# Reordering the returned Q on ScalarE, and scaling K on ScalarE, in a cross-attention and mixture-of-experts kernel

### Which function is being tuned?

```python
def rmsnorm(x, g, eps=EPS):
    var = jnp.mean(jnp.square(x), axis=-1, keepdims=True)
    return x * jax.lax.rsqrt(var + eps) * g
scale = 1.0 / np.sqrt(D)
q = (hidden_states @ Wq).reshape(B, Sq, H, D)
k = (encoder_hidden_states @ Wk).reshape(B, Skv, H, D)
v = (encoder_hidden_states @ Wv).reshape(B, Skv, H, D)
q = rmsnorm(q, gq)
k = rmsnorm(k, gk)
scores = jnp.einsum('bqhd,bkhd->bhqk', q, k) * scale
attn = jax.nn.softmax(scores, axis=-1)
out = jnp.einsum('bhqk,bkhd->bqhd', attn, v)
out = out.reshape(B, Sq, H * D)
return out @ Wo
...
x = x + _L0_xattn_ref(_layernorm(x, axis=-1), ctx_1024, ...)
x = x + _L0_ffn_ref(_layernorm(x, axis=-1), L0_ffn_router_w, L0_ffn_w1, L0_ffn_w2)
```

### What does the change do?

Q's block transpose writes head-major blocks instead of interleaving four heads, the DMA brings them into `q_parts`, and ScalarE copies them into `qT` with each head's 128 columns next to each other, multiplying by gq*gk, which is now one number per partition. The scores wait for that copy. K gets only its row factor, in four ScalarE activations out of PSUM; the GpSimd product and the VectorE product are gone. `qT` has one buffer instead of two. Two semaphores for the softmax's maximum become one, and a part of the routing waits for one more count.

```diff
-            q_blocks, qT = sb("q_blocks", [P, 2, 4, 32, 4]), sb("qT", [P, 2, 4, 32, 4])
-            k_blocks, kT = sb("k_blocks", [P, 2, 4, 4, 32]), sb("kT", [P, 2, 4, 4, 32])
+            q_blocks, k_blocks = (sb(f"{n}_blocks", [P, 2, 4, 4, 32]) for n in "qk")
+            q_parts, kT = (sb(n, [P, 2, 4, 4, 32]) for n in ("q_parts", "kT"))
+            qT = sb("qT", [P, 4, 4, 32])
...
-                            wait(pe, q_here[m.s], (m.before + 1) * 64)
+                            wait(pe, q_packed, u - 1)
                             wait(pe, k_here[m.s], (m.before + 1) * 64)
                             wait(pe, exp_done, u - 2)
                             for h in range(4):
                                 mm = pe.matmul(ps_s[:, h * P:(h + 1) * P].rearrange("p (i r) -> p i r", i=4),
-                                               qT[:, m.s, :, :, h].rearrange("p i r -> p (i r)"),
+                                               qT[:, h, :, :].rearrange("p i r -> p (i r)"),
                                                kT[:, m.s, :, h, :], start=True, stop=True)
...
+                        if there(u, 2):
+
+                            m = Quad(it, n - 2)
+                            wait(act, q_here[m.s], (m.before + 1) * 64)
+                            wait(act, s_mm, u - 2)
+                            nc.scalar.activation(qT.rearrange("p h i r -> p i h r"), q_parts[:, m.s, :, :, :], ACT.Copy,
+                                                 scale=gqk[:, 2:3]).then_inc(q_packed, 1)
                         if there(u):
                             wait(act, k_mm, u + 1)
...
+                            wait(act, norm_step, (u + 1) * NORM)
+                            wait(act, k_turned, u)
+                            for h in range(4):
+                                c = slice(h * P, (h + 1) * P)
+                                ins = nc.scalar.activation(k_sb[:, c], ps_k[:, c], ACT.Copy, scale=rs[:, h:h + 1])
+                            ins.then_inc(k_scaled, 1)
                             wait(act, v_mm, u + 1)
...
-                            turn(ps_q[:, :], m, q_blocks[:, m.s, :, :, :].rearrange("p j r h -> p h j r"), q_sent
+                            turn(ps_q[:, :], m, q_blocks[:, m.s, :, :, :].rearrange("p j h r -> p h j r"), q_sent
...
-                            wait(dve, k_factor, u + 1)
-                            nc.vector.tensor_tensor(k_sb[:, :], ps_k[:, :], k_sb[:, :], ALU.mult
-                                                    ).then_inc(k_scaled, 1)
                             wait(dve, k_scaled, u + 1)
...
-                            pool.wait_ge(norm_step, (u + 1) * NORM)
-                            wait(pool, k_turned, u)
-                            nc.gpsimd.tensor_tensor(
-                                heads4(k_sb[:, :]), over_heads(rs[:, 0:4]),
-                                g_rows[:, 2:3, :].broadcast_to([P, 4, P]), ALU.mult).then_inc(k_factor, 1)
```

More of the change, by code:

```diff
@@ L230, in build @@
             ln1, ln2 = (sb(n, [P, 9]) for n in ("ln1", "ln2"))
-            g_rows = sb("g_rows", [P, 3, P])
+            gqk = sb("gqk", [P, 4])
             logits = sb("logits", [P, E])
@@ L290, in _ @@
                         dve.wait_ge(g_in, 32)
-                        nc.vector.tensor_tensor(g_rows[:, 2, :], g_rows[:, 0, :], g_rows[:, 1, :], ALU.mult
-                                                ).then_inc(setup_done, 1)
+                        nc.vector.tensor_tensor(gqk[:, 2:3], gqk[:, 0:1], gqk[:, 1:2], ALU.mult).then_inc(setup_done, 1)
                     @block.sync
@@ L296, in _ @@
                         for i, g in enumerate((gq, gk)):
-                            sp.dma_start(g_rows[:, i, :], g.rearrange("(o d) -> o d", o=1).broadcast_to([P, D])
-                                         ).then_inc(g_in, 16)
+                            sp.dma_start(gqk[:, i:i + 1], g.rearrange("(p o) -> p o", o=1)).then_inc(g_in, 16)
             TG = iota_t.shape[1]
@@ L457, in attention_pass @@
                     "k_sq q_sq v_out rs_ln rs_guess exp_done pt_out o_hi")
-                k_turned, q_turned, k_factor = sems("k_turned q_turned k_factor")
+                k_turned, q_turned, q_packed = sems("k_turned q_turned q_packed")
                 q_sent, k_sent = sems("q_sent k_sent")
                 q_here, k_here = (sems(f"{n}0 {n}1") for n in ("q_here", "k_here"))
-                norm_step, max_done, bias_done, k_scaled, rden_done, o_lo = sems(
-                    "norm_step max_done bias_done k_scaled rden_done o_lo")
+                norm_step, max_step, k_scaled, rden_done, o_lo = sems(
+                    "norm_step max_step k_scaled rden_done o_lo")
                 y_added, = sems("y_added")
@@ L625, in unit @@
                         if there(u, 1):
-                            fetch(Quad(it, n - 1), q_moved, q_sent, qT, q_here)
+                            fetch(Quad(it, n - 1), q_moved, q_sent, q_parts, q_here)
                         if there(u):
@@ L821, in unit @@
                         if there(u, 2):
-                            wait(act, bias_done, u - 1)
+                            wait(act, max_step, (u - 1) * 2)
                             wait(act, pt_mm, u - 2)
@@ L904, in logits_of @@
                     def logits_of(q, part):
-                        if part == 4:
+                        if part in (2, 4):
                             dve.wait_ge(logits_done, q.b * len(LOGITS) + part)
@@ L1009, in unit @@
                             wait(dve, s_mm, u - 1)
-                            nc.vector.tensor_reduce(smax[:, :], heads4(ps_s[:, :]), AX, ALU.max).then_inc(max_done, 1)
-                            wait(dve, max_done, u - 1)
+                            nc.vector.tensor_reduce(smax[:, :], heads4(ps_s[:, :]), AX, ALU.max).then_inc(max_step, 1)
+                            wait(dve, max_step, (u - 2) * 2 + 1)
                             nc.vector.scalar_tensor_tensor(out=sbias[:, :], in0=smax[:, :], scalar=-1.0,
                                                            in1=sscale[:, n % 2, :], op0=ALU.mult, op1=ALU.mult
-                                                           ).then_inc(bias_done, 1)
+                                                           ).then_inc(max_step, 1)
                         if there(u, 3):
@@ L1096, in unit @@
                             split_c(ahead)
-                        if there(u):
-                            pool.wait_ge(norm_step, (u + 1) * NORM)
-                            wait(pool, k_turned, u)
-                            nc.gpsimd.tensor_tensor(
-                                heads4(k_sb[:, :]), over_heads(rs[:, 0:4]),
-                                g_rows[:, 2:3, :].broadcast_to([P, 4, P]), ALU.mult).then_inc(k_factor, 1)
                         if there(u, 2):
```

### Where does the old version spend its time?

One profiled execution on the slowest core, in us unless ns is written; L12 is line 12 of the kernel. 1 busy time (PEld: TensorE's weight loads), 2 busy tenths in 40 slices (PEclk: granted clock), 3 DMA queues, 4 the chain that ended last, 5 costly groups with the idle time before them and its releaser, 6 DMA issues. The chain is left out here.

```text
span 4020.5 us, 82101 instructions
## 1 busy us (share of the span) xinstructions
PE 3908.8 (97%) x20132; PEld 3421.5 (85%) x20133; DVE 2580.8 (64%) x7321; ACT 1857.2 (46%) x8156; POOL 1358.5 (34%) x1310
## 2 busy tenths in 40 slices
PE   7999999999999996999999999999996999999999
PEld 5888888888888885888888888888885999999998
DVE  5555555555555554899999999999996333333333
ACT  5555555555555554555555555555552222222222
POOL 2232232322223321333333333333332333333333
PEclk9999999999999998999999999999997999999999
DMA  6555555555555555555555555555554655555543
GB/s 202 174 171 184 173 169 177 173 173 180 180 173 169 179 163 184 157 164 162 167 167 164 171 162 160 169 162 170 167 161 142 137 120 117 116 103 112 98 74 55
DMA packets 600209, 623.27 MB, mean 155 GB/s; under 512 B 88143, under 2 KB 395599, under 8 KB 600016
## 3 DMA queue, kind: packets, MB, share of 16 engines
q1 hardware_dynamic: 546368, 555.08, 44.1%
q0 software_dynamic: 34336, 67.28, 9.3%
q10 hardware_dynamic: 19440, 0.15, 0.2%
HBM read 337.12 MB, written 288.76 MB: 156 GB/s over the span
## 5 line engine op out<-in xcount | busy, mean ns | idle before, releaser
L1101 POOL TENSOR_TENSOR k_sb<-rs,g_rows 128x512 f32<-128x512 f32 x256 | 266.2, 1040 | 1757.1 <-DVE rs L874 1757.1
L828 ACT ACTIVATE p_sb<-ps_s,sbias,sscale 128x128 f32<-128x128 f32 x1024 | 455.1, 455 | 445.2 <-DVE sbias L1012 445.2
L712 PE MATMUL ps_s<-kT,qT 128*128 128x128 f32 x2048 | 520.1, 398 | 25.8 <-DMA qT<-q_moved 25.8
L712 PEld LDWEIGHTS ps_s<-kT,qT 128*128 128x128 f32 x2048 | 497.7, 328 | 27.3 <-DMA qT<-q_moved 27.3
L661 PE MATMUL ps_q<-slots,xT_h 128*128 128x512 f32 x1024 | 412.4, 403 | 0.5 <-DVE xT_l L901 0.3
L908 DVE SCALAR_TENSOR_TENSOR ln_room<-x_rows,w_raw 128x512 f32<-128x512 f32 x512 | 409.8, 826 | 2.4
L661 PE MATMUL ps_y<-slots 128*128 128x512 f32 x1024 | 401.6, 392 | 9.4 <-DVE slots L1017 9.4
L663 PE MATMUL ps_y<-slots 128*128 128x512 f32 x1024 | 401.6, 392 | 0.0
L662 PE MATMUL ps_y<-slots 128*128 128x512 f32 x1024 | 400.8, 391 | 0.0
L663 PE MATMUL ps_q<-slots,xT_l 128*128 128x512 f32 x1024 | 400.2, 391 | 0.0
L662 PE MATMUL ps_q<-slots,xT_h 128*128 128x512 f32 x1024 | 400.1, 391 | 0.0
(11 more groups left out here) (170 smaller groups left out, 9737.8 us busy)
## 6 DMA issues: line engine op xcount, KB each, us to landing
k_moved<-k_blocks SPq DMA_DIRECT2D x256, 256.0 KB, 2.1
q_moved<-q_blocks SPq DMA_DIRECT2D x256, 256.0 KB, 2.1
kT<-k_moved SPq DMA_DIRECT2D x1024, 64.0 KB, 2.1
qT<-q_moved SPq DMA_DIRECT2D x1024, 64.0 KB, 2.3
slots<-w_parts SPq DMA_DIRECT2D x64, 352.0 KB, 3.8
ln_room<-in_x SPq DMA_DIRECT2D x64, 256.0 KB, 2.9
c_in<-in_ctxT SPq DMA_DIRECT2D x128, 128.0 KB, 3.3
xT_parts<-xT_h SPq DMA_DIRECT2D x64, 256.0 KB, 2.2
```

What stands on the lines that cost most here:

```text
L712: mm = pe.matmul(ps_s[:, h * P:(h + 1) * P].rearrange("p (i r) -> p i r", i=4), qT[:, m.s, :, :, h].rearrange("p i r -> p (i r)"), kT[:, m ...
L828: ins = nc.scalar.activation(p_sb[:, c], ps_s[:, c], ACT.Exp, bias=sbias[:, h:h + 1], scale=sscale[:, n % 2, h:h + 1], accum_out=den[:, h: ...
L1101: nc.gpsimd.tensor_tensor(heads4(k_sb[:, :]), over_heads(rs[:, 0:4]), g_rows[:, 2:3, :].broadcast_to([P, 4, P]), ALU.mult).then_inc(k_fact ...
```

### What were the times without the change?

| what | value |
|---|---|
| time, median of 3 runs | 4018.38 us (4016.29 to 4018.84) |
| the profiled execution's own time | 4022.37 us |
| its span in the profile | 4020.5 us |
| busy share: TensorE, its weight loads | 97%, 85% |
| busy share: VectorE, ScalarE, GpSimd | 64%, 46%, 34% |
| ScalarE, plain 128x512 copy of PSUM into `pT`, mean | 598 ns |
| ScalarE, Exp of 128x128 with a scale from a tile, mean | 455 ns |
| VectorE, block transpose into `q_blocks`, mean | 1106 ns |
| GpSimd, 128x512 product for `k_sb`, mean | 1040 ns |
| DMA, `qT` from DRAM, issue to landing, median | 2.3 us |

### What happened to the run time?

The edit saved 5.2% of the run time.

| | median | ratio to before | 95% interval |
|---|---|---|---|
| before | 4018.61 us (4016.29 to 4028.22) | | |
| after | 3811.32 us (3807.17 to 3817.51) | 0.9481 | 0.946 to 0.9502 |

The kernel became 207 us faster. The profiled execution of after has a span of 3811.9 us, 208.6 us less than the 4020.5 of before. First the page of after: span, and busy time of each engine with its share and its instructions.

What follows compares the result with a forecast made beforehand. The prediction took TensorE to bound both attention passes. From 4018 us it took 235 us for cheaper scores and added back 15 us for late units, giving 3798 us, with a range of 3765 to 3880 us.

Steps and rivals of the forecast that it cites:

- TensorE bounds both passes, so its work comes off the end: Both attention passes: TensorE busy 1420.81 of 1440 us and 1468.84 of 1510 us, so work saved there should shorten the kernel.
- The scores will cost what P times V costs, 230 to 250 us less: Scores on TensorE: with packed heads they match P times V, saving 230 (loads) to 250 us (matmuls) over 256 units.
- The sum used 235: Forecast sum: 235 us subtracted from 4018 us for the cheaper scores on TensorE.
- The copy and K's activations fit into ScalarE's idle time: ScalarE: 0.6 us copy plus at most 1.8 us for four K activations, 2.4 us on some 6 us a unit.
- VectorE shrinks along with TensorE and does not take over: VectorE, 1340.08 of 1510 us in the second pass: losing the K product, it shrinks about as much as TensorE.
- Its transpose of Q: VectorE's block transpose of Q: with unbroken blocks, probably loses part of its 1.1 us.
- Some 15 us are lost where the copy or VectorE comes late: Units where ScalarE's copy or VectorE comes late: some 15 us of the gain given back.
- A returned Q that lands late: ScalarE holds back its copy, TensorE waits: 4274 us at worst, 4060 if only some units hit; chance of slower 0.07.
- The K part was counted as free: K scaling moved to ScalarE: at most 1.8 us a unit, within its room; VectorE loses the product, GpSimd 1.04 us.

### Why was the prediction right, and where a term was off?

The forecast was 3798 us, in 3765 to 3880; measured was 3811.32.

**The main cause of the gain is where a head's columns of Q lie.** Before, the stationary operand of the scores was read four float32 (16 bytes) apart; after, side by side. The loads of that operand fell from 328 to 193 ns and the scores from 520.1 to 279.3 us of busy time. With the four-element distance put back alone, and all else as after the change, the loads took 328 ns, the scores 520.5 us and the kernel 4021.96 us: the gain was gone (ratio to before 1.0003). The Trainium skill, SBUF - State Buffer, section "Door 1: The DMA port swizzle", says that SBUF is read in lines of 16 bytes, and that full speed needs two accesses or more in a line. The runs agree as far as they go: one float32 in 16 bytes costs 328 ns a load, two cost 199 ns, four 193 ns. The same paragraph calls a stride of up to 4 fp32 free; at four the measurement says otherwise.

**TensorE bounds both passes, so its work comes off the end.** Right: it was busy over 97% of the passes before. It lost 240.9 us of work and the span 208.6.

**The scores will cost what P times V costs, 230 to 250 us less.** Right: 240.8 us less, with loads of 193 ns beside 191 for P times V. The sum used 235.

**The copy and K's activations fit into ScalarE's idle time.** Right. The copy took 717 ns where 0.6 us was supposed, the four K activations 294 us over 256 units, 1.15 us a unit, where 1.8 was the bound. With the slow stride put back, the copy took even 1217 ns and the kernel did not become slower than before.

**VectorE shrinks along with TensorE and does not take over.** Right: over the whole kernel its busy time fell by 335 us (2580.8 to 2245.5), more than TensorE's, and in a stretch of the second pass it is busy 1115 of 1400 us, where it was 1340 of 1510. Its transpose of Q fell from 1106 to 714 ns, as was thought probable.

**Some 15 us are lost where the copy or VectorE comes late.** That some units come late was right, the size was not: this is the mis-sized term. The wait ahead of the scores grew by 32.3 us, from 25.8 to 58.1. The forecast took the copy to start right behind the one into `pT`, which holds when Q is there; it read off when ScalarE would be free, and its sum had nothing for when Q lands. In the second pass Q often was not there: ScalarE stood for it 49 times, 72.7 us, and TensorE behind ScalarE's copy in 36 of some 120 units. A returned Q that lands late was named, but only as the way to a slower kernel; it came true in part, and was paid out of a gain over seven times as large. In a unit where Q came late, its fetch stood on the DMA queue behind five loads and stores. With that fetch put ahead of them the wait fell to 24.9 us and the kernel took 3768.6 us. So of the 58.1 us some 33 are late Q, and the rest is a few long stalls, as before.

**The K part was counted as free, and it paid a little.** With K put back on GpSimd and VectorE and the packed heads kept, the kernel took 3836.95 us, 25.6 more than with the whole change. With the slow stride put back, the copy and the K part together had brought nothing. Here the relief of VectorE and GpSimd was worth something only once the scores were short enough for TensorE to wait for Q.

The sum by TensorE's two terms, work and idle time: 4020.5 - 240.9 + 32.3 = 3811.9 us, the span. The forecast's 235 and 15 were each too small, the first by 6 and the second by 17 us, so the misses partly cancel.

### What carries over to other kernels?

When two groups of matmuls of the same shape differ in time, look at how their stationary operands are laid out: here a float32 operand read 16 bytes apart took twice the time of one read side by side (1.94 against 0.97 us for the eight loads of a unit), and a 0.7 us copy on an engine with room took 240.8 / 256 = 0.94 us a unit off the engine that bounds. When the bounding engine gets shorter, recheck when its operands land; here fetching Q ahead of other transfers on the same DMA queue took off the next 43 us. Judge the relief of a second engine in the kernel as it will be, not as it is: with the scores still slow, scaling K on ScalarE brought, together with the copy of Q, no gain; with the scores short it was worth 26 us.

### What did the runs show of the hardware beyond the forecast?

The 16-byte distance costs more engines than TensorE, in writing as in reading:

| float32 words | side by side (ScalarE, VectorE: in runs of 32) | 8 bytes apart | 16 bytes apart |
|---|---|---|---|
| TensorE weight load, 128 columns, mean | 193 ns | 199 ns | 328 ns |
| ScalarE copy of 128x512 that writes them | 717 ns | 755 ns | 1217 ns |
| VectorE transpose of 128x512 that writes them | 714 ns | not run | 1106 ns |

(The first row is one recorded load; the VectorE figures are after and before.)

VectorE's product with the router's weights (two operands from SBUF, 128x512) fell from a mean of 826 to 690 ns, though the change does not touch it. It was 824 ns with K's products on GpSimd and VectorE put back and 689 with only the stride put back, so it goes with that K work. The timeline of before shows how, GpSimd first:

```profile
2398.40 1.04 POOL L1101 TENSOR_TENSOR k_sb<-rs,g_rows 128x512 f32<-128x512 f32 x1 [6.65 <-DVE rs L874]
...
2398.43 1.55 DVE L908 SCALAR_TENSOR_TENSOR ln_room<-x_rows,w_raw 128x512 f32<-128x512 f32 x1
...
2402.01 0.68 DVE L908 SCALAR_TENSOR_TENSOR ln_room<-x_rows,w_raw 128x512 f32<-128x512 f32 x1
```

The VectorE instruction that starts 0.03 us behind GpSimd's takes 1.55 us, 0.87 more than its neighbour, about what was left of GpSimd's 1.04. Other GpSimd products do the same. Where 1.01, 0.51 or 0.35 us of GpSimd's instruction were left, VectorE's took 1.55, 1.06 or 0.90 us in the trace of before, so it ended some 0.55 us behind GpSimd each time: it stood still and then ran. Between 2000 and 2500 us 43 of the 174 such VectorE products began while a GpSimd product ran, and it befell all of them; 22 stood behind the K product, the others behind products that split the context and the experts' weights. The other 131 took at most 0.72 us. In the same stretch of after, with the K product gone, none of 184 took over 0.74 us. The Trainium skill, SBUF - State Buffer, section "Summary: rules for kernel authors", says that when a VectorE instruction has two SBUF inputs and a GpSimd instruction reads SBUF, the one that issues second is fully blocked until the first has finished; this trace agrees.
